# Pair sums of a CIN layer: one plain float32 matmul per tile, or twelve rounded ones per two tiles on two halves of the array

### Which function is being tuned?

```python
def _cin_layer(X0, Xi, W, b):
    Wr = W.reshape(H, F0_, Fi)
    return jnp.einsum('hjk,bjd,bkd->bhd', Wr, X0, Xi) + b[None, :, None]
Xi = X0
for W, b in Ws:
    Xi = _cin_layer(X0, Xi, W, b)
    res.append(Xi.sum(axis=2))
return jnp.concatenate(res, axis=1)
```

### Which lines change?

The pair sums use x2 and the inputs split into a rounded high part and a low part, three products as in the other layers. Each product is made twice with 64 of the 128 rows: the upper half of the array writes four rows of the tile in one bank, the lower half the other four in a second bank, which is that of z. One event serves two tiles, at chunk 4 of odd tiles. ScalarE rounds x2 and the inputs, GpSimd subtracts for the low parts, and the block diagonals (now two) are placed from SBUF. The event waits until the products formed before it have their low parts, and the next product waits for the save. The chunks of the products move. Elsewhere waits and counts follow, and the host puts the rows in order.

```diff
-FORM_AT = [4 * g for g in range(ZT)]
+PAIR_AT = 4
+FORM_AT = [0, 4, 8, 11, 19, 22, 25]
 ROUND_AT = [r + 1 for r in FORM_AT]
 LOW_AT = [r + 2 for r in FORM_AT]
 SUM_AT = [r + 6 for r in FORM_AT]
...
+FORMS_BEFORE = sum(at < CHUNKS + PAIR_AT for at in FORM_AT)
...
-        z = psum("z", [P, STEP])
...
-        third = psum("third", [P, STEP])
-        pair_ps = third[:, 0:TILE_B * JX].rearrange("k (b j) -> k b j", j=JX)
-        r_ps = third[:, TILE_B * JX:TILE_B * JX + GROUP_B]
+        third = psum("third", [P, 2, STEP])
+        r_ps = third[:, 0, HALF_COLS:HALF_COLS + GROUP_B]
+        z = third[:, 1, :]
...
+        def products_before(e):
+
+            g, t = (2 * e + 3) // TILES, (2 * e + 3) % TILES
+            return ZT * (g + 1) + (FORMS_BEFORE if t == 1 else ZT)
...
-                pe.wait_ge(s_x2, tile + 1)
-                if tile > 0:
-                    pe.wait_ge(s_pair_sb, tile)
...
-                pe.matmul(pair_ps[:, :, :], x2[tile % 2][:, :], diag[par][:, t, :, :],
-                          start=True, stop=True).then_inc(s_pair, 1)
...
+                pe.wait_ge(s_x2l, 2 * e + 2)
+                if e > 0:
+                    pe.wait_ge(s_pair_sb, e)
...
+                pe.wait_ge(s_zl, min(products_before(e), ZT * NSTEPS))
+                for tile in tiles:
+                    par, t, s = tile // TILES % 2, tile % TILES, tile % 2
+                    cols = slice(HALF_B * JX * s, HALF_B * JX * (s + 1))
+                    for x2_part, diag_part, start, stop in ((x2_h, diag_h, True, False), (x2_h, diag_l, False, False),
+                                                            (x2_l, diag_h, False, True)):
+                        for h in range(2):
+                            rows = slice(HALF * h, HALF * h + HALF)
+                            last = pe.matmul(third[:, h, cols], x2_part[tile % 4][rows, :],
+                                             diag_part[par][rows, t, HALF_B * h:HALF_B * (h + 1), :].rearrange(
+                                                 "n b j -> n (b j)"), start=start, stop=stop)
+                last.then_inc(s_pair, 1)
...
-                    if c == PAIR_AT and tile >= 2:
-                        pair_sums(tile - 2)
+                    if c == PAIR_AT and tile >= 3 and tile % 2:
+                        pair_sums((tile - 3) // 2)
...
+                                if k == 0 and g > 0:
+                                    dve.wait_ge(s_pair_sb, 2 * g - 1)
+                                if k == FORMS_BEFORE and g > 0:
+                                    dve.wait_ge(s_pair_sb, 2 * g)
                                 form_z(g + 1, k)
...
+                    if k == 2 and tile >= 1:
+                        low_x2(tile - 1)
+                    if k == 2 and tile % TILES == 0:
+                        low_xn(tile // TILES)
```

More of the change, by code:

```diff
@@ L19 @@
 GROUP_B = GROUP_TILES * TILE_B
+GROUP_PAIRS = GROUP_TILES // 2
+HALF, HALF_B = P // 2, TILE_B // 2
+HALF_COLS = 2 * HALF_B * (FIELDS + 1)
 COPIES = P // FIELDS
@@ L67 @@
 X1_AT = SUM_AT[-1] + 2
-OUT0_AT = X1_AT + 7
-PLAIN_AT = FORM_AT[-1] + 6
-PAIR_AT, SAVE_AT = 4, 6
+OUT0_AT = X1_AT + 6
+PLAIN_AT = FORM_AT[-1] + 7
+FORMS_BEFORE = sum(at < CHUNKS + PAIR_AT for at in FORM_AT)
+SAVE_AT, SPLIT_AT, XN_AT = 6, 6, 4
 R_FROM, R_CHUNKS = CHUNKS + 8, 6
@@ L109, in cin_kernel @@
         y = [psum(f"y{b}", [P, CJ, HID]) for b in range(BANKS)]
-        z = psum("z", [P, STEP])
         x1_ps = psum("x1_ps", [P, STEP])
-        third = psum("third", [P, STEP])
-        pair_ps = third[:, 0:TILE_B * JX].rearrange("k (b j) -> k b j", j=JX)
-        r_ps = third[:, TILE_B * JX:TILE_B * JX + GROUP_B]
+        third = psum("third", [P, 2, STEP])
+        r_ps = third[:, 0, HALF_COLS:HALF_COLS + GROUP_B]
+        z = third[:, 1, :]
         x_ps = psum("x_ps", [P, STEP])
-        w0_a = sb("w0_a", [P, ZT, HID])
-        w0_b = sb("w0_b", [P, ZT, HID])
         w0_h = sb("w0_h", [P, ZT, HID], F32R)
@@ L133, in cin_kernel @@
         xn = [sb(f"xn{p}", [P, TILES, JX]) for p in range(2)]
-        diag = [sb(f"diag{p}", [P, TILES, TILE_B, JX]) for p in range(2)]
+        xn_h = sb("xn_h", [P, TILES, JX], F32R)
+        xn_l = sb("xn_l", [P, TILES, JX], F32R)
+        diag_h = [sb(f"diag_h{p}", [P, TILES, TILE_B, JX], F32R) for p in range(2)]
+        diag_l = [sb(f"diag_l{p}", [P, TILES, TILE_B, JX], F32R) for p in range(2)]
         x1_h = [sb(f"x1_h{p}", [P, STEP], F32R) for p in range(2)]
@@ L143, in cin_kernel @@
         x2 = [sb(f"x2_{p}", [P, HID]) for p in range(2)]
+        x2_h = [sb(f"x2_h{p}", [P, HID], F32R) for p in range(4)]
+        x2_l = [sb(f"x2_l{p}", [P, HID], F32R) for p in range(4)]
         pair = sb("pair", [P, JX, GROUP_B])
@@ L148, in cin_kernel @@
         out2 = sb("out2", [P, BATCH])
+        w0_a = out1[:, 0:ZT * HID].rearrange("p (g m) -> p g m", m=HID)
+        w0_b = out2[:, 0:ZT * HID].rearrange("p (g m) -> p g m", m=HID)
         s_w0_in = sem("s_w0_in")
@@ L182, in cin_kernel @@
         s_x2 = sem("s_x2")
+        s_x2h = sem("s_x2h")
+        s_x2l = sem("s_x2l")
+        s_xnh = sem("s_xnh")
+        s_xnl = sem("s_xnl")
         s_pair = sem("s_pair")
@@ L195, in cin_kernel @@
         CHAIN = NA + 1
-        DIAG_LOADS = 16 * TILE_B
+        DIAG_LOADS = 16 * 2 * TILE_B
         FIRST_SLOTS = (0, 2, 5, XSLOTS)
         LANDED = {1: 1, 2: 1, 3: 1, 4: 2, 5: 2, 6: 2}
+        def products_before(e):
+            g, t = (2 * e + 3) // TILES, (2 * e + 3) % TILES
+            return ZT * (g + 1) + (FORMS_BEFORE if t == 1 else ZT)
         def filled(tile, c):
@@ L214, in place_diag @@
             def place_diag(g):
[L215 to L218, removed]
+                sp.wait_ge(s_xnl, g + 1)
+                for diag, parts in ((diag_h, xn_h), (diag_l, xn_l)):
+                    for b in range(TILE_B):
+                        rows = slice(b * EMB, (b + 1) * EMB)
+                        sp.dma_start(diag[g % 2][rows, :, b, :].bitcast(F32),
+                                     parts[rows, :, :].bitcast(F32)).then_inc(s_diag[g % 2], 16)
             for q in range(3):
@@ L227, in _ @@
                     load_x(1, 0, XSLOTS, s_x[1])
-            sp.wait_ge(s_clear, 2)
-            place_diag(0)
             for g in range(NSTEPS):
@@ L242, in _ @@
                     load_xn(g + 1)
-                    if g > 0:
-                        sp.wait_ge(s_pair, TILES * g)
-                    place_diag(g + 1)
+                if g == 0:
+                    sp.wait_ge(s_clear, 4)
+                if g > 1:
+                    sp.wait_ge(s_pair, TILES // 2 * (g - 1))
+                place_diag(g)
             sp.wait_ge(s_last, 1)
@@ L287, in layer1, with pair_sums @@
                              w1_h[:, js, :], w1_l[:, js, :], True, True).then_inc(s_y[bank], 1)
[L289 to L292, removed]
-                pe.wait_ge(s_x2, tile + 1)
-                if tile > 0:
-                    pe.wait_ge(s_pair_sb, tile)
-                if tile > 0 and tile % GROUP_TILES == 0:
-                    pe.wait_ge(s_out2, tile // GROUP_TILES)
-                pe.matmul(pair_ps[:, :, :], x2[tile % 2][:, :], diag[par][:, t, :, :],
-                          start=True, stop=True).then_inc(s_pair, 1)
+            def pair_sums(e):
+                tiles = (2 * e, 2 * e + 1)
+                for tile in tiles:
+                    if tile % TILES == 0:
+                        pe.wait_ge(s_diag[tile // TILES % 2], DIAG_LOADS * (tile // TILES // 2 + 1))
+                pe.wait_ge(s_x2l, 2 * e + 2)
+                if e > 0:
+                    pe.wait_ge(s_pair_sb, e)
+                if e > 0 and e % GROUP_PAIRS == 0:
+                    pe.wait_ge(s_out2, e // GROUP_PAIRS)
+                pe.wait_ge(s_zl, min(products_before(e), ZT * NSTEPS))
+                for tile in tiles:
+                    par, t, s = tile // TILES % 2, tile % TILES, tile % 2
[8 more added lines that the diff above has]
+                last.then_inc(s_pair, 1)
             def layer2(i, js):
                 if js.start == 0:
-                    pe.wait_ge(s_pair_sb, GROUP_TILES * (i + 1))
+                    pe.wait_ge(s_pair_sb, GROUP_PAIRS * (i + 1))
                     if i > 0:
@@ L337, in _ @@
                     layer1(tile, c)
-            pair_sums(NTILES - 2)
-            pair_sums(NTILES - 1)
+            pair_sums(NTILES // 2 - 1)
             layer2(NGROUPS - 1, slice(0, FIELDS))
@@ L378, in weigh, with round_xn, round_x2, save_pair @@
                 last.then_inc(s_act, 1)
[L380 to L386, removed]
+            def round_xn(g):
+                if g > 0:
+                    act.wait_ge(s_diag[(g - 1) % 2], DIAG_LOADS * ((g - 1) // 2 + 1))
+                act.activation(xn_h[:, :, :], xn[g % 2][:, :, :], ACT.Copy).then_inc(s_xnh, 1)
+            def round_x2(tile):
+                act.wait_ge(s_x2, tile + 1)
+                if tile >= 4:
+                    act.wait_ge(s_pair, tile // 2 - 1)
```

(42 more changed lines are left out.)

### What did one profiled run look like?

The page is one execution under the profiler, slowest core; times in us unless marked ns, Lnnn a source line. Parts: engine busy times, 40 slices in busy tenths (PEclk is TensorE's granted clock), DMA queues, the critical chain, the costliest instruction groups (busy, mean ns, idle before and its releaser), DMA issues.

```text
span 1186.6 us, 20506 instructions
## 1 busy us (share of the span) xinstructions
PE 1159.3 (98%) x5328; PEld 954.7 (80%) x5328; DVE 1005.7 (85%) x2965; ACT 916.2 (77%) x2989; POOL 921.1 (78%) x912
## 2 busy tenths in 40 slices
PE   4999999999999999999999999999999999999996
PEld 2888888888888888888888888888888888888885
DVE  5999996999879997899969999699996999969972
ACT  4888885888768886788858888588885888868882
POOL 4888885888768887788867888588885888858883
PEclk9999999999999999999999999999999999999998
DMA  8322220122221122221122221122220222202001
GB/s 303 153 86 86 86 84 17 72 86 86 86 80 33 60 86 86 84 86 36 54 87 85 85 86 48 42 86 85 85 86 4 86 86 86 85 7 82 7 1 54
DMA packets 32837, 89.73 MB, mean 76 GB/s; under 512 B 22096, under 2 KB 26448, under 8 KB 28496
## 3 DMA queue, kind: packets, MB, share of 16 engines
q1 hardware_dynamic: 32000, 87.45, 20.5%
q10 hardware_dynamic: 720, 0.98, 0.3%
HBM read 86.84 MB, written 1.57 MB: 75 GB/s over the span
## 4 chain that ended last, share of the span: by engine, by line
PE 94%; POOL 3%; DMA 1%; DVE 1%; issue 1%; ACT 0%; POOLq 0%; ACTq 0%; DVEq 0%
PE y L261 23%; PE y L259 23%; PE y L260 23%; PE third L310 6%; PE third L299 6%; PE x_ps L259 4%; PE x_ps L261 4%; PE x_ps L260 4%; POOL acc_a L561 3%; DMA w_b<-w0b 1%; PE x_ps L272 1%; POOL x L561 0%; DVE z_l L455 0%; ACT z_h L350 0%; ACT prod L376 0%
## 5 line engine op out<-in xcount | busy, mean ns | idle before, releaser
L561 POOL TENSOR_TENSOR acc_a<-acc_a,prod 128x512 f32<-128x512 f32 x512 | 663.6, 1296 | 185.1 <-ACT prod L376 147.8
L376 ACT ACTIVATE prod<-y,xn 128x128 f32<-128x128 f32 x2048 | 585.9, 373 | 191.8 <-PE y L261 173.9
L486 DVE SCALAR_TENSOR_TENSOR acc_d<-y,xn,acc_d 128x128 f32<-128x128 f32 x2176 | 615.4, 342 | 75.7 <-PE y L261 72.3
L259 PE MATMUL y<-w_h,x_h 128*128 128x512 f32 (+1 forms) x1280 | 531.7, 415 | 1.7 <-DVE x_l L461 1.7
L261 PE MATMUL y<-w_h,x_l 128*128 128x512 f32 (+1 forms) x1280 | 498.0, 389 | 0.0
L260 PE MATMUL y<-w_l,x_h 128*128 128x512 f32 (+1 forms) x1280 | 497.6, 389 | 0.0
L260 PEld LDWEIGHTS y<-w_l,x_h 128*128 128x128 f32 x1280 | 241.9, 189 | 56.4
L259 PEld LDWEIGHTS y<-w_h,x_h 128*128 128x128 f32 x1280 | 241.4, 189 | 56.7 <-DVE x_l L461 2.0
L261 PEld LDWEIGHTS y<-w_h,x_l 128*128 128x128 f32 x1280 | 241.0, 188 | 50.4
L376 ACT ACTIVATE acc_a<-y,xn 128x128 f32<-128x128 f32 x512 | 146.6, 374 | 35.3 <-PE y L261 30.0
L350 ACT ACTIVATE z_h<-z 128x512 fp32r<-128x512 f32 (+1 forms) x221 | 133.8, 606 | 9.2 <-DVE z L444 5.9
(11 more groups left out here) (36 smaller groups left out, 533.5 us busy)
## 6 DMA issues: line engine op xcount, KB each, us to landing
xa<-x_all SPq DMA_DIRECT2D x31, 2304.0 KB, 8.5
diag<-x_row SPq DMA_DIRECT2D x256, 10.0 KB, 2.0
xn<-x_row SPq DMA_DIRECT2D x32, 80.0 KB, 8.0
w_s<-w SPq DMA_DIRECT2D x1, 2496.0 KB, 14.4
pair<-w SPq DMA_DIRECT2D x9, 256.0 KB, 15.8
out<-out SPq DMA_DIRECT2D x3, 512.0 KB, 2.6
xa<-x_all SPq DMA_DIRECT2D x1, 1024.0 KB, 10.0
xa<-x_all SPq DMA_DIRECT2D x1, 768.0 KB, 7.5
```

Source lines behind the costliest of these rows:

```text
L259: pe.matmul(out_, w_h, m_h, start=start, stop=False)
L376: last = act.activation(dst[:, s, :], y[bank][:, s, :], ACT.Copy, scale=xn[g % 2][:, t, CJ * c + s:CJ * c + s + 1])
L486: step = dve.scalar_tensor_tensor(out=acc, in0=y[bank][:, s, :], scalar=x, in1=acc if f else b1_row[:, :], op0=ALU.mult, op1=ALU.add)
L561: return pool.tensor_tensor(out_, in0, in1, ALU.add)
```

### What were the times without the change?

| what | value |
|---|---|
| time, median of 3 runs | 1190.03 us (1189.29 to 1190.05) |
| profiled execution | 1188.42 us, span 1186.6 us |
| PE (TensorE) busy | 1159.3 us, 98% |
| DVE (VectorE) busy | 1005.7 us, 85% |
| ACT (ScalarE) busy | 916.2 us, 77% |
| POOL (GpSimd) busy | 921.1 us, 78% |
| mean granted TensorE clock | 0.994 of full speed |
| chain that ended last | PE 94%, POOL 3%, DMA 1%, DVE 1% |

### What happened to the run time?

The kernel now needs 2.4% more time.

The changed kernel takes 1218.26 us (median of 4 runs, 1217.73 to 1218.92) where the kernel before takes 1189.66 in the same comparison: a ratio of 1.0241, with a 95% interval from 1.0224 to 1.0259. It is slower by 28.6 us.

The account below looks back on a forecast made before the run. The prediction took TensorE, busy 98% of the span, to bound the kernel. From 1190 us it subtracted 21 for the pair sums, added 12 for the chunk 14 wait and 1 for the tail: 1182 us, between 1160 and 1212.

Parts of the forecast that it names:

- TensorE bounds the kernel, so waits given to it count almost in full: Whole kernel: TensorE is busy 98% of the span, so time removed or waits added count almost fully; other engines 85% at most.
- A new wait at chunk 14, 0.25 to 0.8 us, I take 12 us in all: Chunk 14: TensorE waits for the fourth product's low part from VectorE, 31 times, 8 to 25 us, taken as 12.
- The case for the upper end: Chunk 14: up to 0.8 us of wait where TensorE comes 0.54 us earlier, without the pair sum of the tile before.
- Twelve short matmuls take 0.75 us per event, a gain of 21 us: Pair sums on TensorE: 64 groups of twelve 160-column matmuls, 48 us, replace 128 plain sums of 0.54 us, 69 us.
- The second event has its products done long before: Second pair event of each step: its products are finished long before TensorE gets there, so no wait was counted.
- The extra rounding fits into idle time and lengthens the tail by 1 us: ScalarE and GpSimd: the added rounding work fits into their idle time, but lengthens the kernel's tail by about 1 us.

### Why was the prediction wrong?

The forecast was 1182 us, between 1160 and 1212; the measured time is 1218.26.

**Main cause of the outcome.** A step is 40 chunks of layer 1, and twice in it, at chunks 14 and 34, stands a pair event, the twelve short matmuls that make the pair sums of two tiles. Half of the pair sums lie in the bank of layer 0's products, so the event at chunk 14 waits for the low part of the fourth product, which VectorE has ready only after an unbroken chain of low part, product, four weighings and low part. TensorE, which bounds the kernel, stood idle for 0.53 us before the event. With the event moved one chunk (0.70 us of TensorE's work) later and nothing else changed, the time fell from 1218.26 to 1196.63 us: 21.6 of the 28.6 us. With that wait added to the kernel before, beside the new chunks of the products, the time rose from 1190.36 to 1203.40 us. And there was next to nothing to set against it: without a wait the event is hardly faster than what it replaces.

**TensorE bounds the kernel, so waits given to it count almost in full: right.** The wait and what hung on it, 0.69 us in each of 30 steps, make 20.7 us of the 21.6 that the later event gave back.

**A new wait at chunk 14, 0.25 to 0.8 us, I take 12 us in all: the mechanism was right, the size too small.** The forecast had the chain on VectorE in its right order and length (3.0 us, measured 3.03) and a range of 8 to 25 us, and then took a value below the middle. It was 0.56 us at the event and 0.13 us more before chunk 0 of the next step, about 21 us in 30 steps (the forecast counted 31; the last step has no product to wait for). The case for the upper end was in the forecast: without the pair sum at chunk 4, TensorE comes earlier. On the kernel before, where that pair sum stays, the same wait cost 13.0 us. That TensorE's earlier arrival makes the difference fits, but was not tested by itself.

**Twelve short matmuls take 0.75 us per event, a gain of 21 us: this is the step that failed.** An event without a wait takes 1.03 us where two plain pair sums take 1.08, so 64 events gain about 3 us. Two terms were off. A rounded matmul of 160 columns takes 0.112 us, not the 0.085 read off a line through 512 and 384 columns (the two rows, 0.23 and 0.18, give 0.09): twelve of them on all rows took 1.34 us, and on two halves each pair took 0.112. And going into the halves and out of them takes 0.36 us per event, more than half of the 0.67 us that the six pairs take; the forecast had left about 0.25 for both, above the 0.5 us of the pairs. The halves themselves do run side by side: with all rows in place of 64 the kernel took 1245.02 us.

**The second event has its products done long before: right.** It took 1.03 us with no wait.

**The extra rounding fits into idle time and lengthens the tail by 1 us: only in part.** From the last chunk's start to the end it is 25.8 us where it was 24.1. The last step, which has no products to make, took 2.0 us more than before: there ScalarE, which must round x2, waits for GpSimd, which also makes the low parts, and TensorE waits for ScalarE. The idle time was a mean over the run; at the end there was little of it (GpSimd was busy for 28.7 of 31.0 us).

**Waits for layer 1's banks had no term in the forecast.** They came to 0.32 us per step, about 8 us over the 24 steps without layer 2. The new chunks of the products alone cost nothing (1190.36 us). Moving ScalarE's rounding of x2 two chunks on, beside the event one chunk later, gained nothing (1195.97 against 1196.63 us); TensorE's waits at that place were then for VectorE alone. What remains as a cause is TensorE coming earlier to a stretch where VectorE has two operations at one chunk, which was argued, not shown.

Together: 1182 + 18 (no gain in the event) + 9 (wait) + 8 (banks) + 1 (tail) + 2 (last step) = 1220, where 1218.26 was measured. With the event and the wait at their measured sizes and nothing else, 1190 - 3 + 21 + 1 = 1209 us would by this sum have been slower than before and still in the range; the waits for banks and the last step took the time beyond 1212.

### What carries over to other kernels?

Before two uses share a bank, ask at what moment the second one comes to it and when the first one's last reader is done on its own engine: a dependency that is free one chunk later can cost the bounding engine half a microsecond in every step. When work is removed from the bounding engine, it arrives earlier everywhere behind, and waits that had no slack appear there. And idle time of an engine is to be looked for stretch by stretch: the last step can be bound by an engine that the mean over the run calls idle. Don't extend a cost per column down to sizes that no row shows: short matmuls can have another limit, and a group of matmuls on halves of the array pays for its entry and exit, here 0.36 us against 0.67 for the six pairs between them, so a longer group would spread that.

### What did the runs show of the hardware?

Short rounded matmuls of 160 columns start 0.112 us apart, as singles on 128 rows and as pairs on 64 rows each; between 384 and 512 columns (0.176 and 0.232 us) each 100 columns add 0.044 us. The weight loads of the changed kernel's TensorE around an event, each of 128 columns:

```profile
643.61 0.19 PEld L284 LDWEIGHTS y<-w_h,x_l 128*128 128x128 f32 x1
644.16 0.19 PEld L333 LDWEIGHTS third<-diag_h,x_h 64*128 64x128 f32 x2 [0.37 <-issue]
644.27 0.19 PEld L333 LDWEIGHTS third<-diag_l,x_h 64*128 64x128 f32 x2
...
644.99 0.19 PEld L282 LDWEIGHTS y<-w_h,x_h 128*128 128x128 f32 x1
645.10 0.19 PEld L283 LDWEIGHTS y<-w_l,x_h 128*128 128x128 f32 x1
```

The load starts are 0.11 us apart too (each record lasts 0.19 us, so they overlap), which makes the load the likely limit of the short matmuls; no run changed the load's columns to show it. The Trainium skill, "TensorE: Matmul & The Clock Gate", section "LDWEIGHTS (loading the stationary operand)", puts a load at its columns divided by 1.2 in ns, whatever the rows: an estimate of 107 ns for 128 columns, with which the starts in the trace agree (0.11 us apart on 64 rows, and on 128 from 644.99 to 645.10).

In ordinary running the load starts one matmul ahead: the one at 643.61 belongs to the matmul of 643.84. The first load of the halves starts at 644.16, with its own matmul and 0.09 us after the time of the last long one was up; the first one behind the event, at 644.99, does the same. So no load was done ahead across either border. The Trainium skill, "TensorEngine Tiling (Array Packing)", section "Key Properties", says that a change of tiling mode drains TensorE. The trace fits that, with 0.36 us for the two borders of an event, and nothing lost there with the twelve matmuls on all rows (1.34 us, 12 x 0.112); the ends of matmuls are modelled in it, so no row shows the array empty at the border.
